# Nucleus attention on one core: work moved between engines at the starts of the steps, in the guess of the cut, and in the final norm

### What does this kernel compute?

```python
def top_p_attention(X):
    logits = (X @ W1.T @ W2.T) @ (X @ W3.T).T
    probs = softmax(logits)
    # keep the largest entries of a row until 0.9 of its mass is held
    sp = sort_descending(probs); cs = cumsum(sp)
    A = probs * unsort(cs - sp < 0.9)
    return A / max(A.sum(-1), 1e-12)

X = relu(layernorm(x))
R = adj + eye; R = R / R.sum(-1)
Xf = Xa = X; Z = 0
for n in range(2):
    A = top_p_attention(Xa)
    Xf = R @ Xf
    Xa = A @ Xa
    Z = Z + Xf @ U1[n].T + Xa @ U2[n].T
out = x + layernorm(X + Z) * ln_g + ln_b
```

### What does the change do?

The moments of the first tile's logits come ahead of its logits, on TensorE and VectorE. VectorE counts tile 0 under its first cut in place of ScalarE's Sign pass. The second copy of q in step 1 is VectorE's for all groups. In GpSimd's program two operations move from the first guess to the beginning of the next, and parts of the last guess move to the end of the next. The mask of a tile stands ahead of the maximum of a later tile, and that of the last tile comes in two halves. The final norm's 28 early tiles are loaded earlier, in two transfers; ScalarE sums them and squares 14 of them ahead of the last mask, and VectorE keeps the other squares.

```diff
                         load_adj(step, p + 1, range(AB, AC))
                     if p + 2 < PAIRS:
                         load_adj(step, p + 2, range(AB))
+                    if step == 1 and p == PAIRS - 2:
+                        sp.wait_ge(turn_full, fill_of_turn(1, NT - BUFS) + NB)
+                        sp.wait_ge(stored, stored_before(1, PAIRS - 3))
+                        sp.dma_start(z_early[:, 0:EARLY - 2, :], z_dram[:, 0:EARLY - 2, :]).then_inc(z_early_loaded, 16)
+                    if step == 1 and p == PAIRS - 1:
+                        sp.wait_ge(stored, stored_before(1, PAIRS - 2))
+                        sp.dma_start(z_early[:, EARLY - 2:EARLY, :], z_dram[:, EARLY - 2:EARLY, :]).then_inc(z_pair_loaded, 16)
...
@@ -363,9 +380,6 @@
...
-            sp.wait_ge(turn_full, fill_of_turn(1, NT - BUFS) + NB)
-            sp.wait_ge(stored, stored_before(1, PAIRS - 2))
-            sp.dma_start(z_early, z_dram[:, 0:EARLY, :]).then_inc(z_early_loaded, 16)
...
-                if n >= NB + 2 and n - 2 < NB + BEFORE_LAST:
-                    pe.wait_ge(q_twice, n - NB - 1)
...
-                pe.wait_ge(masked, NT * step + t + 1)
+                pe.wait_ge(masked, masks_before(step, t) + 1)
                 for f in range(NB):
+                    if t == NT - 1 and f == NB // 2:
+                        pe.wait_ge(masked, masks_before(step, t) + 2)
...
-                logits_of(step, 0, range(0, 2))
                 moments_of(step)
-                logits_of(step, 0, range(2, NC))
+                logits_of(step, 0)
...
                     if step == 1 and g < BEFORE_LAST:
                         keys, part = keys_of(g)
-                        act.activation(q_sb[DA:2 * DA, cols], ps_logits[0:DA, i, 0:BANK], ACT.Copy).then_inc(q_twice, 1)
                         act.activation(keys, ps_logits[DA:2 * DA, i, 0:BANK], ACT.Copy, accum_out=part).then_inc(k_copied, 1)
...
                 act.activation(unused[:], bufs[:, buf, :], ACT.Relu, scale=-1.0, bias=point[:, buf, 0:1],
-                               accum_out=raw[:, buf, 0:1]).then_inc(eval_ready, 1)
+                               accum_out=raw[:, buf, 0:1]).then_inc(eval_ready, 2 if t == 0 else 1)
                 act.wait_ge(density_ready, n + 1)
                 act.activation(point[:, buf, 1:3], expo[:, buf, 1:3], ACT.Exp).then_inc(nodes_ready, 1)
+                if t == 0:
+                    return
...
+
+            def sums_of(tiles):
+
+                act.wait_ge(eval_ready, passes(1, NT))
+                act.wait_ge(z_early_loaded, 16)
+                if EARLY - 1 in tiles:
+                    act.wait_ge(z_pair_loaded, 16)
+                for tile in tiles:
+                    act.activation(unused[:, bass.ts(tile, D)], z_early[:, tile, :], ACT.Copy,
+                                   accum_out=stat[:, 0, tile:tile + 1]).then_inc(z_summed, 1)
+
+            def squares_of(tiles):
+
+                act.wait_ge(z_mean_ready, 1)
+                for tile in tiles:
+                    act.activation(unused[:, bass.ts(tile, D)], z_early[:, tile, :], ACT.Square, bias=stat[:, 1, tile:tile + 1],
+                                   accum_out=stat[:, 5, tile:tile + 1]).then_inc(z_squared, 1)
...
+                    if step == 1 and t == NT - 2:
+                        sums_of(range(EARLY - 2))
...
                     build_qk(1, range(BEFORE_LAST))
-                take_turned(step, NT - 1)
+                if step == 1:
+                    sums_of(range(EARLY - 2, EARLY))
+                    squares_of(range(BY_ACT))
+                    act.activation(warm[:], stat[:, 3, 0:1], ACT.Sqrt)
+                take_turned(step, NT - 1, lambda f: root(0) if step == 1 and f == NB - 3 else None)
...
                 take_finished(step, PAIRS - 1, 0)
                 take_finished(step, PAIRS - 1, 1)
-            root(0)
             root(1)
...
                 pool.sem_inc(guess_ready, 1)
-                beside(pool.tensor_scalar(tenth, mass, 1.0 - TOP_P, None, mul))
-                beside(pool.tensor_scalar(off_total[:, par, :], dropped[:], mass, None, mul))
                 beside(pool.tensor_scalar(minus_x, x, -1.0, None, mul))
...
+                mass = mass_of[:, par:par + 1]
                 restart()
+                beside(pool.tensor_scalar(off_total[:, par, :], dropped[:], mass, None, mul))
+                link(pool.tensor_scalar(tenth, mass, 1.0 - TOP_P, None, mul))
                 pool.wait_ge(nodes_ready, n + 1)
...
-                beside(pool.tensor_scalar(few, found, N - FEW, 2.0, ALU.is_gt, mul))
+                beside(pool.tensor_scalar(few, found, N - FEW, 2.0 if step == 0 else 16.0, ALU.is_gt, mul))
...
                 pool.wait_ge(eval_ready, before + 2)
+                if t == 0:
+                    pool.wait_ge(counted, step + 1)
...
                 link(pool.tensor_scalar(grown, grown, 0.05, 20.0, high, low))
-                link(pool.tensor_tensor(second, grown, cut, mul))
+                link(pool.tensor_scalar(second, grown, cut, few, mul, high))
                 pool.sem_inc(guess_ready, 1)
...
                 link(pool.tensor_scalar(spacing, spacing, 1.0, twice, add, mul))
+                beside(pool.tensor_tensor(half_back, half_back, spacing, mul))
+                beside(pool.tensor_scalar(gap_back, gap_back, AHEAD, spacing, add, mul))
                 link(pool.tensor_scalar(tilt, tilt, 0.5, None, add))
+                link(pool.tensor_tensor(tilt, tilt, second, mul))
...
                 link(pool.tensor_scalar(crossed, raw[:, par, 2:3], -1.0, raw[:, par, 1:2], mul, add))
-                beside(pool.tensor_scalar(gap, crossed, half_back, gap_back, mul, add))
+                beside(pool.tensor_scalar(move, crossed, half_back, gap_back, mul, add))
                 link(pool.tensor_scalar(count, crossed, -1.0, crossed, mul, high))
                 link(pool.tensor_scalar(count, count, SHRINK, None, add))
-                beside(pool.tensor_scalar(move, gap, AHEAD, spacing, add, mul))
                 link(pool.tensor_tensor(count, count, minus_one[:], ALU.pow))
                 link(pool.tensor_scalar(move, move, count, 1.0, mul, low))
                 link(pool.tensor_scalar(move, move, -0.8, None, high))
-                link(pool.tensor_scalar(grown, move, tilt, 1.0, mul, add))
-                link(pool.tensor_scalar(grown, grown, move, 1.0, mul, add))
-                link(pool.tensor_scalar(top_of[:, par:par + 1], grown, second, few, mul, high))
+                link(pool.tensor_scalar(grown, move, tilt, second, mul, add))
+                link(pool.tensor_scalar(top_of[:, par:par + 1], grown, move, second, mul, add))
                 pool.sem_inc(guess_ready, 1)
...
                 add_z(step, PAIRS - 2)
+                if step == 1:
+                    early = slice(0, EARLY)
+                    pool.wait_ge(z_summed, EARLY)
+                    pool.tensor_scalar(stat[:, 1, early], stat[:, 0, early], -1.0 / D, None, mul).then_inc(z_mean_ready, 1)
                 add_z(step, PAIRS - 1)
...
+                    if step == 1:
                         dve.wait_ge(q_copied, n + 1)
                         dve.tensor_copy(q_sb[DA:2 * DA, bass.ts(g, BANK)], q_sb[0:DA, bass.ts(g, BANK)])\
                             .then_inc(q_twice, 1)
...
+            def count_first(step):
+
+                restart()
+                dve.wait_ge(point_ready, NT * step + 1)
+                link(dve.tensor_scalar(below[:], bufs[:, 0, :], point[:, 0, 0:1], None, ALU.is_lt, ALU.add, accum_out=s[:, 4:5]))
+                dve.tensor_scalar(raw[:, 0, 1:2], s[:, 4:5], 2.0, -float(N), ALU.mult, ALU.add).then_inc(counted, 1)
...
+                if t < NT - 1:
+                    dve.scalar_tensor_tensor(out=e, in0=e, scalar=next_below, in1=e, op0=is_gt, op1=mul,
+                                             accum_out=kept[:, t:t + 1]).then_inc(masked, 1)
+                else:
+                    for half in range(2):
+                        part = e[:, bass.ts(half, N // 2)]
+                        dve.scalar_tensor_tensor(out=part, in0=part, scalar=next_below, in1=part, op0=is_gt, op1=mul,
+                                                 accum_out=kept_half[:, half:half + 1]).then_inc(masked, 1)
+                    dve.wait_ge(masked, masks_before(step, t) + 2)
+                    link(dve.tensor_tensor(kept[:, t:t + 1], kept_half[:, 0:1], kept_half[:, 1:2], add))
                 if ahead:
                     maximum(step, t + 3)
-                dve.scalar_tensor_tensor(out=e, in0=e, scalar=next_below, in1=e, op0=is_gt, op1=mul,
-                                         accum_out=kept[:, t:t + 1]).then_inc(masked, 1)
                 if t % 2:
                     pair = slice(t - 1, t + 1)
-                    dve.wait_ge(masked, NT * step + t + 1)
+                    if t < NT - 1:
+                        dve.wait_ge(masked, masks_before(step, t) + 1)
```

(44 more changed lines are left out.)

### What does the profiler show before the change?

How to read it: one execution, slowest core, us unless ns; L and a number is a source line. 1 busy time by engine, 2 the same in 40 slices (tenths; PEclk the granted TensorE clock), 3 DMA queues, 4 the chain that set the end, 5 groups by cost and what they waited for, 6 DMA issues and landing times.

```text
span 1913.5 us, 26016 instructions
## 1 busy us (share of the span) xinstructions
PE 1600.6 (84%) x8012; PEld 1192.7 (62%) x8012; DVE 1685.7 (88%) x3991; ACT 1384.5 (72%) x1571; POOL 1200.5 (63%) x2426
## 2 busy tenths in 40 slices
PE   5779999899999899997849759596995998799883
PEld 3456777677767677776436547474764766576672
DVE  6789999899999999984679999998988998989888
ACT  4668888788888788886488648484875878687851
POOL 0536666366666366661478748676886788788860
PEclk9889999899999999999869979797998999899996
DMA  6245555355555455545222222022321332221222
GB/s 234 91 174 177 184 171 172 125 184 171 176 174 177 157 173 180 182 142 204 66 79 82 80 66 94 29 94 89 94 65 36 95 94 89 82 93 65 77 83 71
DMA packets 67672, 233.08 MB, mean 122 GB/s; under 512 B 6848, under 2 KB 28672, under 8 KB 62464
## 3 DMA queue, kind: packets, MB, share of 16 engines
q1 hardware_dynamic: 62112, 163.47, 26.4%
q10 hardware_dynamic: 5344, 67.32, 9.4%
HBM read 218.45 MB, written 12.32 MB: 121 GB/s over the span
## 4 chain that ended last, share of the span: by engine, by line
POOL 29%; DVE 27%; PE 25%; issue 11%; ACT 6%; DMA 1%; ACTq 1%; DVEq 0%; POOLq 0%; SPq 0%
PE ps_adj L529 8%; PE ps_turn L502 6%; DVE small L1169 5%; POOL g L941 5%; PE ps_logits L478 4%; DVE bufs L1125 4%; PE ps_att L516 4%; DVE below L1163 4%; DVE bufs L1326 3%; ACT probs_t L726 2%; POOL g L984 2%; DVE window L1184 1%; DVE small L1183 1%; POOL g L982 1%; POOL g L983 1%
## 5 line engine op out<-in xcount | busy, mean ns | idle before, releaser
L502 PE MATMUL ps_turn<-eye_sb,bufs 128*128 128x128 f32 x2048 | 328.1, 308 | 246.3 <-DVE bufs L1326 195.6
L726 ACT ACTIVATE probs_t<-ps_turn 128x512 f32<-128x512 f32 x512 | 287.2, 597 | 312.0 <-PE ps_turn L502 300.3
L502 PEld LDWEIGHTS ps_turn<-eye_sb,bufs 128*128 128x128 f32 x2048 | 245.3, 154 | 332.1 <-DVE bufs L1326 205.9
L516 PE MATMUL ps_att<-probs_t,xa 128*128 128x256 f32 x1920 | 429.9, 382 | 1.4 <-ACT probs_t L726 1.4
L516 PEld LDWEIGHTS ps_att<-probs_t,xa 128*128 128x128 f32 x1920 | 360.0, 190 | 90.9 <-issue 42.4
L1163 DVE SCALAR_TENSOR_TENSOR below<-bufs,top_of 128x4096 f32<-128x4096 f32 x65 | 291.5, 4484 | 67.4 <-POOLq L988 56.6
L1169 DVE MAX8 small<-below 128x8 f32<-128x256 f32 x1040 | 345.7, 410 | 0.0
L1125 DVE TENSOR_SCALAR_CACHE_REDUCE bufs<-ps_logits 128x1024 f32<-128x1024 f32 x256 | 301.3, 1210 | 14.0 <-PE ps_logits L478 12.7
L1326 DVE SCALAR_TENSOR_TENSOR bufs<-bufs,tests 128x4096 f32<-128x4096 f32 x64 | 286.9, 4483 | 19.1 <-remote 13.8
L478 PE MATMUL ps_logits<-k_sb,q_sb 64*128 64x512 f32 x1024 | 264.4, 632 | 4.6 <-DVE bufs L1125 4.4
L692 ACT ACTIVATE bufs<-bufs,neg_max 128x2048 f32<-128x2048 f32 x128 | 254.6, 1993 | 4.5 <-DVE neg_max L1131 4.5
(11 more groups left out here) (255 smaller groups left out, 2055.1 us busy)
## 6 DMA issues: line engine op xcount, KB each, us to landing
adj_buf<-adj_t SPq DMA_DIRECT2D x256, 512.0 KB, 4.5
xf<-adj ACTq DMA_DIRECT2D x32, 2048.0 KB, 7.6
z_sum<-z_pair SPq DMA_DIRECT2D x30, 128.0 KB, 1.8
xa<-x SPq DMA_DIRECT2D x8, 256.0 KB, 5.2
probs_t<-x SPq DMA_DIRECT2D x1, 2048.0 KB, 11.0
x_shifted<-probs_t SPq DMA_DIRECT2D x1, 2048.0 KB, 6.9
xa_next<-fin SPq DMA_DIRECT2D x16, 128.0 KB, 2.0
xf_next<-fin SPq DMA_DIRECT2D x16, 128.0 KB, 2.0
```

The source lines that it names most:

```text
L502: mm = pe.transpose(ps_turn[:, f % 2, j * P:(j + 1) * P], bufs[:, buf, blk * P:(blk + 1) * P], eye_sb[:])
L516: mm = pe.matmul(ps_att[:, 0:2 * P], xa[:, j, :], probs_t[:, j, :], start=(j == 0), stop=(j == NT - 1))
L726: act.activation(probs_t[:, 4 * f:4 * f + 4, par * P:(par + 1) * P], ps_turn[:, f % 2, :].rearrange("p (j i) -> p j i", i=P), ACT.Copy).th ...
```

### What were the times without the change?

| | |
|---|---|
| median of 3 runs | 1910.47 us |
| profiled execution | 1915.29 us, its span 1913.5 us |
| busy: PE / DVE / ACT / POOL | 84% / 88% / 72% / 63% |
| granted TensorE clock, mean | 0.93 of full speed |
| chain that ended last, by engine | POOL 29%, DVE 27%, PE 25%, issue 11%, ACT 6% |

### Faster or slower?

The edit hardly moved the run time (-0.46%).

| | before | after |
|---|---|---|
| median of 5 runs | 1910.47 us (1908.8 to 1911.93) | 1900.93 us (1900.08 to 1903.82) |
| ratio to before | | 0.9954, 95% interval 0.9943 to 0.9966 |
| span of the profiled execution | 1913.5 us | 1901.1 us |
| busy DVE / ACT / POOL | 88% / 72% / 63% | 89% / 73% / 63% |

The page of the changed kernel: the chain that ended last, and VectorE's group of the pass under the guess (L1216, L1163 before), with busy time, mean and idle time before it. The mask is L1378 here (L1326 before), the last tile's halves are L1383.

A forecast was written before the change was run, and what follows sets the result against it. The prediction took ScalarE and PE to bound the way between steps, mostly GpSimd step 1, and VectorE's norm the end. From 1910.47 us, -3 - 4.5 - 4 + 5 - 8 = -14.5 us gave 1896 us, range 1884 to 1908.

The forecast's parts named there:

- five terms of its sum: Copies of q -3, moments between the steps -4.5, same order in step 0 -4, GpSimd rounds +5, norm -8: -14.5 us.
- the beginning of step 0: Start of step 0: putting the moments ahead of the logits there too gains about 4 us; that stretch was not looked at.
- the final norm: End of the kernel: the sum and half of the squaring and its reduce go to ScalarE, about -8 us.
- The last pair: End of the kernel: started earlier by the halved mask, it should be ready before VectorE comes to it.
- VectorE's count of tile 0: Tile 0: counting on VectorE adds little, as the chain there ran through GpSimd's guess of tile 1.
- The way between the steps: Between the steps: copies of q moved to VectorE, -3 us, and moments ahead of two logits chunks and takes, -4.5 us.
- The copies of q taken off ScalarE: Between the steps: five lower-half copies, 0.59 us each on ScalarE, go to idle VectorE, about -3 us.
- the moments first: Between the steps: moments precede two logits chunks and their takes, so GpSimd's fit, guesses and first search start 4.5 us earlier.
- GpSimd in step 1: Step 1: a GpSimd round gets some 0.3 us longer over about 17 tiles where GpSimd leads, +5 us.
- The mask ahead of the maximum: Per tile: VectorE's work stays the same and TensorE starts some 0.2 us earlier, worth 0 to 2 us.

### Why was the prediction right and where it was wrong?

The forecast was 1896 us (1884 to 1908) for 1910.47 before; the kernel took 1900.93, 0.9954 of the time before. The side and the range were right. Of the five terms of its sum one was sized well, two were 1.3 to 1.4 us too large, one came to nothing that can be told, and one came out on the other side of zero. That the sum ended near is in part luck: the beginning of step 0 came out 10 us worse than its term, and most of that was made up by 5 us of cost in GpSimd that did not come and by 2.4 us more at the end.

- **The main cause is the final norm.** The forecast took 8 us off VectorE's path to the end, by moving a sum of 28 tiles and half of the squares to ScalarE ahead of the last mask. With that division alone undone, and all else of the change kept, the kernel took 1909.27 us against 1909.35 for the kernel before (ratio 1.000, 0.9991 to 1.001), so the rest of the change adds up to nothing, within 2 us. In the trace the norm's division is worth 7.6 us.
- **The end gained 10.4 us in the trace, not 8.** What lies above the norm's 7.6 us is a wait for code ahead of the last mask (3.64 us before, 1.00 after), which moved to tile 29, where VectorE waits for a guess anyway. Two tiny instructions more in each step of a kernel without VectorE's count moved it in the same way (3.26 us to 1.00 at the last mask). The last pair, which was to be ready before VectorE comes to it, was 0.61 us late.
- **The start of step 0 was the step that failed, and in it the count.** The forecast credited 4 us there for putting the moments ahead of the logits, by analogy with step 1 and without a look at that stretch, and held VectorE's count of tile 0 for nearly free. GpSimd's guess for the first search did come 4.4 us earlier, but that search began 2.2 us later: the count waited for the first cut and held up the takes of tiles 2 and 3. With ScalarE's Sign pass put back the first search began at 80.70 us, 3.6 us ahead of the kernel before and close to the credit, for 86.46 in the changed kernel, and the kernel took 1897.5 us. With VectorE's program then filled up to the same length it took 1896.07 us, a span of 1894.1 for 1901.1 us, so the count costs 7 us. (Where the steps meet it did cost nothing: the first search of step 1 comes 95.6 us behind the last tile's pass of step 0 with the count, and 96.0 us without it.) The late takes also pushed the adjacency loads back (they were issued from 86.97 to 99.4 us) and into the 2 MB row load issued at 99.51 us, and the first mask waited 7.96 us for its code, for 3.85 before. With the row load issued later this wait was 3.60 us, and the mask began at 104.72 for 109.46 us. Together that is a loss of 6.2 us where 4 were credited.
- **The way between the steps: 7.5 us forecast, 7.7 measured, but not by the terms.** The copies of q taken off ScalarE gave 1.7 us up to the attention product, for 3 in the sum; the moments first gave 3.1, for 4.5. What makes up for it is the attention's last product, which started at full clock (1.2 us for the first eight matmuls, 2.1 before), and GpSimd's shorter first guesses, about 1.6 and 1.3 us. These shares are read off the two chains; no run tried one by itself.
- **GpSimd in step 1: +5 us forecast, nothing measured.** With the old guesses in the new kernel the time was 1901.79 us, 0.9959 of the kernel before against 0.9954: no different. Where GpSimd leads, the new guesses do cost the forecast's 0.3 us per round (26.03 for 25.72 us with the old ones). What the sum left out is the latency behind a failed search, where VectorE waits for one guess from its beginning: there the shorter last guess gives back 0.7 us (24.23 for 24.91). The whole of step 1 is 0.65 us shorter in the two profiles, but that can't be told from nothing, or from a loss of 3 us: with only the early loads moved, the kernel before ran these tiles 3.5 us faster than in its own profile.
- **The mask ahead of the maximum** had 0 to 2 us in the forecast and was not tried by itself. In step 0, where VectorE leads, every other tile went from 24.43 to 24.22 us, and by tile 22 0.9 us had come in; but tile 22 then took 25.39 us for 24.27, and at tile 31 the kernel was as far behind as at tile 1 (6.31 and 6.20 us). That tile, too, goes with the length of VectorE's program: with ScalarE's count it took 24.17 us, and with the two tiny instructions added 25.42.

The Trainium skill's page "Runtime: NRT & Kernel Launch", section "Instruction fetch mechanics", says that a taken branch whose target isn't loaded forces a fetch by DMA before the engine can go on. The traces agree: the waits stand behind the branch over the further search, moved when the program's length changed, and each of those ahead of the first mask ended 1.9 us behind the start of one packet of 8 KB on an instruction queue. That packet started 6.0 us after VectorE's last work in the changed kernel (at 107.50 us, as the other transfers ended) and 1.7 us after it with the row load issued later (at 102.79). Ahead of the last mask with ScalarE's Sign pass put back, where no other transfer ran, it was 1.4 us. So the fetch came later where other transfers were under way; whether it is asked for late or waits in line, no run shows.

### What carries over to other kernels?

Work moved to an idle engine is idle time's only if nothing that others wait for stands behind it in that engine's program: ask what is queued behind it, and from when its own input is there. Work ahead of the last dependency is taken off the path in full, as the norm's sum and squares were. Where a program has branches, two instructions more can move a wait for code to another tile, so a difference of 2 to 3 us between variants should be looked for in the trace before it is put down to an edit.

### What was not expected of the hardware?

- A wait of VectorE for its code grew from 3.85 to 7.96 us at the same place of the program, with transfers at 320 to 460 GB/s beside it, and fell to 3.60 us when one of them was moved. The 8 KB fetch itself took 0.3 to 0.4 us each time, and VectorE went on 1.9 us behind its start; what grew was the time until the fetch started, from 1.9 to 6.0 us.
- TensorE's clock where the steps meet: in the kernel before it stood idle for 2.13 us ahead of the attention's last product and was then granted 0.50 of full speed (the 1.2 GHz level) for 3.2 us; in the changed kernel it stood idle for 1.26 us ahead of the same product and kept 1.00 (2.4 GHz). In the 4.00 us ahead of it TensorE was busy alike, for 1.95 and 2.00 us. The other runs go the same way: 2.12 us idle and 2.08 us for the first eight matmuls where only the early loads were moved, and 1.26 us idle and 1.16 us for them in four of the five others, in which ScalarE's copies are gone too. The product's stretch, before and then after (its busy times are those of PE, PEld, DVE, ACT and POOL; the last three numbers are the granted clock, the share of the transfers and GB/s):

```profile
892.80:896.00 3.20, 3.12 (x14) 3.12 (x15) 0.00 (x0) 0.67 (x3) 0.00 (x0) 0.50 0.02 5
```

```profile
897.00:900.00 3.00, 2.53 (x22) 2.53 (x23) 0.50 (x2) 1.51 (x3) 0.00 (x0) 1.00 0.01 5
```

- GpSimd's addition of 128x256 took 0.72 us in the kernel before, where it started 0.04 us ahead of a pass of VectorE with two inputs from SBUF (4.43 us instead of 3.89), and 4.25 us in the changed kernel, where it started 0.63 us behind such a pass; it ended 0.6 us behind that pass (1892.59 and 1892.00). The Trainium skill's page "SBUF — State Buffer", section "Who interferes with whom", says that a VectorE instruction with two inputs from SBUF contends with a GpSimd instruction that reads SBUF. The trace agrees with the 4.25 us. At the end of this kernel that sets when the last pair is ready.
